# An attention stage on one core, rewritten: 64-row products in banks of their own, centering folded into the weights, another order in the feed-forward loop

**Trace summary.** One profiled execution on the slowest core, in us unless ns is written; L12 is line 12 of the kernel. 1 busy time (PEld: TensorE's weight loads), 2 busy tenths in 40 slices (PEclk: granted clock), 3 DMA queues, 4 the chain that ended last, 5 costly groups with the idle time before them and its releaser, 6 DMA issues. The chain is left out here.

```text
span 2992.2 us, 83210 instructions
## 1 busy us (share of the span) xinstructions
PE 2150.8 (72%) x32398; PEld 1359.8 (45%) x32424; DVE 1887.3 (63%) x3327; ACT 1744.7 (58%) x1972; POOL 238.4 (8%) x168
## 2 busy tenths in 40 slices
PE   2556789847878847879847778978874636777775
PEld 0333644425734425645425554432223425666665
DVE  4455467688556768657669747750006767888887
ACT  2333534356656757657666656759983116777775
POOL 0000000000000000000000000000000003444443
PEclk9778989978989978989979889989997669999999
DMA  5444569877558977458887468874431000000000
GB/s 182 156 151 159 226 234 311 302 242 256 210 194 294 317 251 259 173 219 295 296 279 259 144 239 301 310 252 155 153 113 31 1 0 1 0 0 0 0 0 21
DMA packets 198103, 522.78 MB, mean 175 GB/s; under 512 B 43293, under 2 KB 46493, under 8 KB 189725
## 3 DMA queue, kind: packets, MB, share of 16 engines
q1 hardware_dynamic: 187660, 485.74, 47.5%
q10 hardware_dynamic: 9216, 33.56, 2.9%
q0 software_dynamic: 1072, 1.32, 0.1%
HBM read 348.28 MB, written 173.28 MB: 174 GB/s over the span
## 5 line engine op out<-in xcount | busy, mean ns | idle before, releaser
L586 ACT ACTIVATE y_in<-y_in,bn_scale_shift 128x1024 f32<-128x1024 f32 x448 | 548.4, 1235 | 133.1 <-DMA y_in<-y_scratch 121.9
L628 ACT ACTIVATE row_modes<-ps,layer_params 128x1024 f32<-128x1024 f32 x256 | 285.0, 1113 | 376.0 <-PE ps L482 365.0
L751 DVE STREAM_TRANSPOSE arena<-y_in 128x1024 f32<-128x1024 f32 x256 | 306.0, 1223 | 199.9 <-ACT y_in L578 140.5
L390 PE MATMUL ps<-arena,c_w_forward 32*32 32x512 f32 x4096 | 206.5, 826 | 255.0 <-DVE mode_weights L758 131.0
L482 PEld LDWEIGHTS ps<-c_w_inverse,arena 64*128 64x128 f32 x4096 | 271.3, 202 | 229.7 <-issue 229.7
L476 PE MATMUL ps<-y_in,pointwise_w 64*64 64x512 f32 x2048 | 300.9, 656 | 82.3 <-DVE arena L793 73.6
L482 PE MATMUL ps<-c_w_inverse,arena 64*128 64x128 f32 x4096 | 322.4, 301 | 0.0
L799 DVE BATCH_NORM_STATS2 bn_stats<-row_modes 128x512 f32 (+1 forms) x256 | 172.4, 674 | 235.2 <-ACT row_modes L628 235.2
L793 DVE STREAM_TRANSPOSE arena<-ps 128x512 f32<-128x512 f32 x256 | 248.6, 1043 | 92.9 <-PE ps L461 90.8
L1185 PE MATMUL pm<-w_ffn_centered,message_t 128*64 128x130 f32 x2880 | 187.4, 280 | 117.7 <-ACT message_t L1272 117.7
L1058 POOL TENSOR_TENSOR tokens_normed<-tokens_normed,ffn_bias 128x768 f32<-128x768 f32 x120 | 216.8, 1806 | 516.5 <-DVE tokens_normed L1456 516.5
(11 more groups left out here) (167 smaller groups left out, 3368.3 us busy)
## 6 DMA issues: line engine op xcount, KB each, us to landing
y_in<-y_scratch SPq DMA_DIRECT2D x512, 512.0 KB, 5.1
mode_weights<-in_modew SPq DMA_DIRECT2D x64, 1024.0 KB, 7.3
y_scratch<-row_modes SPq DMA_DIRECT2D x256, 256.0 KB, 4.3
y_scratch<-row_modes SPq DMA_DIRECT2D x512, 128.0 KB, 4.5
y_scratch<-y_in ACTq DMA_DIRECT2D x64, 512.0 KB, 3.6
mode_weights<-x_parts SPq DMA_DIRECT2D x96, 72.0 KB
x_parts<-modes SPq DMA_DIRECT2D x12, 192.0 KB, 2.6
modes<-in_x SPq DMA_DIRECT2D x4, 384.0 KB, 6.4
```

The source lines that it names most:

```text
L390: last = pe.matmul(ps1[cb][32 * j:32 * j + 32, :], C1[row, wh, :], xts[i][row, j * 32:j * 32 + 32, wh, n * 16:n * 16 + 16], start=(wh == 0 ...
L586: act.activation(YC[:, k % 4, :], YC[:, k % 4, :], ACT.Gelu, bias=SS[:, 1:2], scale=SS[:, 0:1]).then_inc(s_hc, 1)
L628: act.activation(YO[k % 4], psY[k % 2][:, :], ACT.Identity, bias=PRM[:, 2:3]).then_inc(s_ye, 1)
L751: dve.transpose(XT[i][:, k * CH:k * CH + CH], YC[:, k % 4, :]).then_inc(s_xt, 1)
```

**Timings so far.**

| what | value |
|---|---|
| time, median of 3 | 2994.94 us (2994.13 to 2998.03) |
| profiled execution, its time / its span | 2994.15 us / 2992.2 us |
| last token tile of the first part on VectorE | at 2236.20 us |
| first row sums of the second part on VectorE | at 2247.99 us |
| attention, VectorE busy, 2254 to 2484 us | 154.70 us of 230 |
| granted TensorE clock, 2254-2262 / 2262-2300 / 2300-2340 / 2340-2380 / 2380-2420 / 2420-2484 | 0.50 / 0.72 / 0.77 / 0.66 / 0.87 / 0.52 |
| feed-forward, 2484 to 2980 us: busy PE / DVE / ACT / POOL | 374.14 / 419.42 / 360.44 / 216.78 us of 496, clock 1.00 |
| hidden layer, first half: 128-row products of 512 columns | 24 records, mean 677 ns, 14.2 us busy |
| elsewhere in this kernel (L551): 64-row products of 512 columns | 512 records, mean 627 ns, 130.8 us busy |

**Task.**

```python
h = L0_tok(x, ...)                            # Fourier layers: unchanged by this change
h = jnp.concatenate([h, txt], axis=1)         # (32, 192, 64)
h = h + attn(_layernorm(h), ...)
h = h + ffn(_layernorm(h), ...)
return h

def attn(x, Wq, Wk, Wv, Wm, W1, W2, g1, b1, g2, b2):
    q, k, v = [(x @ w).reshape(N, L, 8, 8) for w in (Wq, Wk, Wv)]
    Q, K, v = elu(q) + 1.0, elu(k) + 1.0, v / L
    KV = jnp.einsum('nshd,nshv->nhdv', K, v)
    Z = 1.0 / (jnp.einsum('nlhd,nhd->nlh', Q, K.sum(axis=1)) + ATT_EPS)
    msg = (jnp.einsum('nlhd,nhdv,nlh->nlhv', Q, KV, Z) * L).reshape(N, L, C) @ Wm
    msg = _layernorm(msg, g1, b1)
    h = relu(jnp.concatenate([x, msg], axis=-1) @ W1) @ W2
    return x + _layernorm(h, g2, b2)

def step(h):                                  # ffn: 30 times
    h = h + 0.01 * jnp.tanh(h)
    h = _layernorm(h * jax.nn.sigmoid(h), ln_w, ln_b)
    return h @ W.T + b
```

**Patch.** The diff, cut to what changes the work. Text tokens are loaded from the input and not from the scratch tensor; tiles 0 to 15 hold the image tokens of two batch rows each, and tiles 16 to 47 the text of one batch row each. Four more weight transfers are counted (32 for 28). The mean over channels is subtracted by weights multiplied on chip by a centering matrix; gains and biases of the norms go into weights too. Row sums of a stage no longer wait for one another (`settled`). The last two pieces concern the feed-forward loop (the order of ScalarE) and the store of the result.

```diff
-            eng.dma_start(hcat[:, H:H + TXT, :], t["txt"]).then_inc(s_txt, 16)
...
+        ORDER = (2, 3, 4, 5, 0, 1)
...
+            for g in range(2, NG):
+                eng.dma_start(grp(HT, g), t["txt"][(g - 2) * 8:(g - 1) * 8].rearrange("b s c -> s b c")).then_inc(s_ht[g], 16)
+            for g in range(2):
+                for two in range(2):
+                    eng.dma_start(HT[64 * two:64 * two + 64, g * 8:g * 8 + 8, :],
+                                  image(hcat, two)[:, g * 8:g * 8 + 8, :]).then_inc(s_ht[g], 16)
...                                                                          # GpSimd
+            for n, g in enumerate(ORDER):
+                eng.wait_ge(s_xn, n + 1)
+                eng.tensor_tensor(grp(HT, g), grp(HT, g), grp(XN, g), ALU.add).then_inc(s_sk, 1)
+            b2 = GB[:, 0:1, :].broadcast_to((128, 8, C))
+            for n, g in enumerate(ORDER):
+                eng.wait_ge(s_sk, n + 1)
+                eng.tensor_tensor(grp(HT, g), grp(HT, g), b2, ALU.add).then_inc(s_sk, 1)
...
+            for k in range(PARTS):
+                eng.wait_ge(s_xn, NG + (12 * k + 11) // 8 + 1)
+                eng.nop().then_inc(s_r, 1)
+            eng.wait_ge(s_mean, 1)
+            for k in range(PARTS):
+                x = HT[:, k * PT:(k + 1) * PT, :]
+                means = MEAN[:, 1, k * PT:(k + 1) * PT].rearrange("p (t o) -> p t o", o=1).broadcast_to((128, PT, C))
+                eng.wait_ge(s_xn, 2 * NG)
+                eng.tensor_tensor(x, x, means, ALU.add).then_inc(s_back, 1)
...                                                                          # TensorE: products of weights first
+            pe.matmul(PS[0][:, 0:128], WMT[:, :], CEN[:, :], start=True, stop=True)
+            pe.matmul(PS[1][:, 0:1], W1M[0:64, :], COL[0:64, 1:2], start=True, stop=True)
+            pe.matmul(PS[1][0:64, 1:2], CEN[0:64, 0:64], COL[0:64, 2:3], start=True, stop=True).then_inc(s_wp, 1)
+            pe.wait_ge(s_ws, 4)
+            pe.matmul(PS[2][0:64, 0:64], G2C[:, :], CEN[0:64, 0:64], start=True, stop=True)
+            pe.matmul(PS[3][:, 0:128], CEN[:, :], WA[:, :], start=True, stop=True)
+            pe.matmul(PS[4][:, 0:64], LNBR[:, :], WF[0:64, 0:64], start=True, stop=True).then_inc(s_wp, 1)
+            pe.wait_ge(s_ws, 8)
+            pe.matmul(PS[5][:, 0:129], W2T[:, :], R2[:, :], start=True, stop=True).then_inc(s_wp, 1)
...                                                                          # keys and values
+                for kv in range(2):
+                    for i in range(4):
+                        for h in range(2):
+                            row = slice(64 * h, 64 * h + 64)
+                            last = pe.matmul(PS[4 * (u % 2) + 2 * kv + h][:, i * 64:i * 64 + 64], XNT[row, u * 4 + i, :],
+                                             WKV[row, kv * 64:kv * 64 + 64], start=True, stop=True)
+                last.then_inc(s_kv, 1)
...                                                                          # contexts between the queries
+            query(0)
+            query(1)
+            for g in range(2, NG):
+                context(2 * (g - 2))
+                context(2 * (g - 2) + 1)
+                query(g)
...                                                                          # messages, 72 columns
+                        o = PS[2 * (u % 3) + h][:, i * 128:i * 128 + C + 8]
+                        if j >= 16:
+                            last = pe.matmul(o, QT[row, j // 2, :], KVM[row, j - 16, :], start=True, stop=True)
+                        else:
+                            for n in range(2):
+                                last = pe.matmul(o[n * 64:n * 64 + 64, :], QT[row, j // 2, n * 64:n * 64 + 64],
+                                                 KVM[row, 2 * j + n, :], start=True, stop=True)
...
+            for u in range(3):
+                message(u)
+            for u in range(3, NG):
+                turn_message(u - 3)
+                message(u)
+            for g in range(3):
+                turn_message(3 + g)
+                project(2 * g)
+                project(2 * g + 1)
...                                                                          # hidden layer
-                pe.matmul(PS[6 + u % 2][:, :], W1X[:, u % 2, :], pairs(XNT, g), start=True, stop=False)
-                pe.matmul(PS[6 + u % 2][:, :], W1M[:, u % 2, :], pairs(MT, g), start=False, stop=True).then_inc(s_h, 1)
+                for n in range(2):
+                    for h in range(2):
+                        row = slice(64 * h, 64 * h + 64)
+                        last = pe.matmul(PS[2 * (g % 2) + h][:, :], (W1X, W1G)[n][row, :], pairs((XNT, MT)[n], g)[row, :],
+                                         start=(n == 0), stop=(n == 1))
...                                                                          # second weight, in three passes
+            def width(g, columns, o):
+                for j in range(8):
+                    for half in range(2):
+                        last = pe.matmul(o(j)[half * 64:half * 64 + 64, :],
+                                         HIDT[:, j % 2, g * 4 + j // 2, half * 64:half * 64 + 64], W2R[:, columns],
+                                         start=True, stop=True)
+                return last
...
+            for g in range(NG):
+                pe.wait_ge(s_he, 2 * NG if g >= 4 else 2 * g + 2)
+                pe.wait_ge(s_pn, NG)
+                pe.wait_ge(s_pte, NG)
+                width(g, slice(0, 64), spread_bank(g)).then_inc(s_o, 1)
+            for g in range(NG):
+                pe.wait_ge(s_sq[2], g + 1)
+                width(g, slice(64, 128), spread_bank(g)).then_inc(s_og, 1)
+            for g in range(NG):
+                last = width(g, slice(128, 129), lambda j, g=g: PS[3][:, g * 8 + j:g * 8 + j + 1])
+            last.then_inc(s_om, 1)
...                                                                          # VectorE: messages
+                step(dve.tensor_scalar(root, src[:, :, :, C:C + 8], ATT_EPS, None, ALU.add))
+                step(dve.reciprocal(root, root))
+                for h in range(2):
+                    out_ = by_pairs(MS, u)[:, h].rearrange("p i (n d) -> p i n d", d=8)
+                    r = root[:, h].rearrange("p i (n o) -> p i n o", o=1).broadcast_to((128, 4, 8, 8))
+                    dve.scalar_tensor_tensor(out=out_, in0=src[:, h, :, 0:C].rearrange("p i (n d) -> p i n d", d=8),
+                                             scalar=float(L), in1=r, op0=ALU.mult, op1=ALU.mult).then_inc(s_me, 1)
...                                                                          # VectorE: norms 1, 2 and 3
+            roots(1, NATURAL, E)
+            dve.wait_ge(s_mte, NG)
             for g in range(NG):
+                dve.tensor_tensor(grp(MS, g), bank(g), spread(ST[:, 3, :], g), ALU.mult).then_inc(s_pn, 1)
+            dve.wait_ge(s_sk, 2 * NG)
+            settled(dve.tensor_reduce(MEAN[:, 0, g * 8:g * 8 + 8], grp(HT, g), axis=AX.X, op=ALU.add) for g in range(NG))
+            step(dve.tensor_scalar(MEAN[:, 0, :], MEAN[:, 0, :], 1.0 / C, None, ALU.mult))
+            settled(dve.tensor_tensor(grp(HT, g), grp(HT, g), spread(MEAN[:, 0, :], g), ALU.subtract) for g in range(NG))
+            roots(2, NATURAL, E)
...
+            scaled_rows(0)
+            for g in range(1, NG):
+                scaled_rows(g)
+                added_rows(g - 1)
+            added_rows(NG - 1)
+            dve.wait_ge(s_om, 1)
+            step(dve.tensor_tensor(ST[:, 6, :], PS[3][:, 0:NT], ST[:, 3, :], ALU.mult))
+            dve.tensor_tensor(MEAN[:, 1, :], MEAN[:, 0, :], ST[:, 6, :], ALU.add).then_inc(s_mean, 1)
+            roots(3, NATURAL, D)
...                                                                          # feed-forward loop, a slot of ScalarE
                 if this:
                     tanh(m, k)
+                if one:
+                    read_turned(m - 1, (k - 1) % PARTS)
                 if two:
                     mean_square(m - 2, (k - 2) % PARTS)
-                if one:
-                    read_turned(m - 1, (k - 1) % PARTS)
                 if this:
                     gate(m, k)
...                                                                          # end: sums and stores by groups
+            slot(PARTS * ITERS, 0, this=False)
+            finish(0)
+            finish(1)
+            slot(PARTS * ITERS + 1, 1, this=False)
+            for g in range(2, NG):
+                finish(g)
```

More of the change, by code:

```diff
@@ L919, in build_mixer @@
         ST = sb("row_stats", [128, 8, NT])
+        MEAN = sb("token_means", [128, 2, NT])
+        ROOT = sb("message_roots", [128, 2, 2, 4, 8])
         WQ = sb("w_q", [128, 128])
[L921 to L926, removed]
+        WKV = sb("w_kv", [128, 128])
+        WMT = sb("w_m_t", [128, 128])
+        WMC = sb("w_m_centered", [128, 128])
+        W1X = sb("w_1_x", [128, 128])
```

(143 more changed lines are left out.)

292 lines of the change are left out of this document (156 added, 136 removed).

**Effect.** The edit saved 4.9% of the run time.

The changed kernel takes 2847.18 us (median of 4 runs, 2845.71 to 2849.39), the kernel before 2994.53 us (4 runs, 2990.19 to 2998.03). The ratio is 0.9508, with a 95% interval of 0.9495 to 0.9521. The forecast was 2868 us, 2838 to 2902 us.

What follows compares the result with a forecast made beforehand. One chain: attention paced by VectorE where busy and TensorE in between, then the loop, paced by VectorE after the change. Attention minus 85, loop minus 37, end minus 5 make minus 127 us: 2868 us, range 2838 to 2902.

Steps and rivals of the forecast that it cites:

- Loop: Feed-forward loop: with ScalarE's read ahead, VectorE sets the pace and its 0.31 us wait goes in 119 slots, minus 37 us.
- The danger that the forecast named: Reordered loop: mean square lands behind the read, VectorE waits about 1.1 us more a slot, about 3035 us; slower 0.02.
- Messages: Attention: 31 us of messages become about 12 with 8 columns a tile and six rounds, minus 19 us.
- the norm after the projection: Attention: this norm loses row sums, centering and both gain passes, 6 x 0.69 us each, minus 18 us.
- the stretch up to the next row sums on VectorE: Hidden layer: TensorE's stretch, 27.3 us of idle VectorE, halves as 64-row products run side by side, minus 13 us.
- what stands behind it: Behind the hidden layer: 65 us of norms, gains and residual sums become 31, minus 34 us.
- The three passes of the second weight, named as a risk: Behind the hidden layer: many short products at a granted clock near 0.5 to 0.9 could cost twice the figure.
- Keys, queries, contexts: Attention: keys, queries and contexts, interleaved, get shorter, minus 9 us.
- Start: Before the first transpose: more weight transfers and a chain of weight products add 8 us.
- End: Kernel's end: 3.7 us of sums and one store become one or two groups and small stores, minus 5 us.

**Why the prediction was right in its direction and range, and short by 20 us.**

**The main cause.** The change took 147 us off: 51 to 54 us by the order of two instructions of ScalarE in the feed-forward loop, and 87 us between the first row sums and the first slot of the loop, most of it where VectorE's passes followed one another without a gap. The first was isolated: the new order alone, put into the kernel before, took 2943.87 us beside 2997.56. In the second, three pieces were put back one at a time into the changed kernel: the reciprocals over all 64 columns of a tile cost 16 us, the gain and bias passes of two norms 15 us, the 128-row products of the hidden layer 10 us, together 41 us. The rest of those 87 us was read from the two traces and not isolated. What is left of the 147 us, some 7, is the store and a shorter first part, which is within its spread. Behind the second weight VectorE made 72 passes of 128 by 512 before the loop and makes 30 now, 42 fewer (twelve of them gain and bias passes that were among those put back) at 0.61 to 0.73 us from start to start, 26 to 31 us. The centering is in the weights, and GpSimd adds the normed tokens and the bias (6 + 6 passes, 14.8 us) while VectorE does other things.

**Loop: right mechanism, size too small.** The forecast was that ScalarE's wait for the square sums held back the read that TensorE needs, that with the read ahead VectorE would set the pace, and that 0.31 us a slot, 37 us, would go. The pace is VectorE's, but a slot fell by 0.43 us, from 4.13 to 3.70, and from the first slot to the end of the span 53 us went when the new order alone was put into the kernel before. The term was mis-sized because 0.31 us is counted from the end of the record of the nudge (VectorE's addition of 0.01 tanh), 0.96 us after its start, while an instruction that need not wait starts 0.87 us after it. From the nudge to the next instruction the kernel before took 1.26 us and the changed one 0.87: the wait was 0.39 us. The remaining 0.04 us is in the other starts, 0.02 from the scaling to the nudge and 0.02 over the ten small instructions. The Trainium skill (VectorE: DVE Perf Modes, "The DRAIN you can't avoid") says that a next operation that is not held starts before the pipe of the one ahead is empty; the trace agrees, 0.87 us from start to start of a record that is 0.94 us long. The danger that the forecast named, a mean square that comes 1.1 us too late behind the read, did not arise: it is done 0.51 us before VectorE comes to it.

**Messages, both norms, hidden layer, residual: right, 10 us short.** Forecast were 19, 18, 13 and 34 us, 84 in all; the three stretches from the first message to the first slot lost 34.4, 34.3 and 25.3 us, 94 in all. Cut as the forecast cut them, where VectorE ends a piece of its work: the messages went from 31.0 to 9.1 us (minus 22 for minus 19), the norm after the projection from 32.6 to 11.4 us (minus 21 for minus 18, where four times six passes of 0.69 us are 16.6 and not 18), the stretch up to the next row sums on VectorE, which was its wait for the hidden layer, from 27.3 to 14.7 us (minus 12.5 for minus 13), and what stands behind it from 63.7 to 25.4 us (minus 38 for minus 34). Six reciprocals of 64 columns take 0.55 us each where twelve of 256 took 1.75. TensorE's products of the hidden layer went from 23.5 us (2384.77 to 2408.25) to 10.5 us (2344.35 to 2354.85), 13.0 us as forecast, but not for the forecast reason alone: with products of 128 rows put back into the changed kernel they took 20.7 us, so that 10.2 us are the 64-row products side by side and 2.8 us are the clock, which was granted at 0.54 over the first 7 us of them before. That the term fits is in part luck. For products of 64 rows the Trainium skill (TensorEngine Tiling (Array Packing), "Theoretical Speedup") gives up to twice the rate where at most 64 rows are contracted; the trace agrees: 0.86 us a pair, and 1.72 us when the same products were made of 128 rows against padded weights. The three passes of the second weight, named as a risk, stayed in the shadow of VectorE but for 1.35 us, at a clock of 1.00 until 2368 us, where the risk had put 0.5 to 0.9. The third pass, of one column, takes 203 ns a product, that of 64 columns 222; the Trainium skill (TensorEngine Tiling (Array Packing), "Instruction Overhead") says that a product of one column is as long as one of 60, and the trace comes near it.

**Keys, queries, contexts: wrong by 8 us.** Forecast was minus 9 us; it came to minus 0.9, made of plus 7.0 for keys and values and minus 7.9 for queries and contexts. The step that failed took the interleaving for a gain without asking what frees a set of banks. With four banks to a group of keys there are two sets, and the sum that frees a set stands on VectorE behind the clip of the next group, so TensorE and VectorE took turns: 3.68 us of products at a clock of 0.50 and 1.43 us of standing still, 5.11 us a group of eight tiles, where before two groups of four tiles took 2.5 us. With the sum ahead of the clip, as tried in a kernel of its own, a group took 3.41 us: the turns account for 1.7 us of a group, and the small products at the low clock for the rest. But that kernel took 2852.02 us, no less than the changed one, since the messages then fell under the low clock and lost 7.5 us.

**Start: right.** Forecast were 8 us for more transfers and a chain of weight products; it was 7.5. TensorE's first turn before stood at 2270.18 us and not at about 2272. The last transfer landed 24.2 us after the first row sums where it had been 22.2 us, and the products of weights hold the first turn back for 4.3 us more, 2267.93 to 2272.22 us; the last 1.2 us lie between the first turn and the first clip of keys.

**First part: not forecast.** It was 4.3 us shorter in the profiles. Over the eight profiles of this case the first row sums start at 2247.99 and 2246.81 us with the text copy, and at 2243.70, 2247.01, 2246.22, 2244.28, 2243.34 and 2251.68 us without it. That spread covers the difference, so that it cannot be put down to the change.

**End: right in kind, a little too large.** Last scaling to end fell by 6.5 us, but 2.8 us of the sums now stand ahead of the last scaling, so that 3.7 us is what sums and stores by groups brought; forecast were 5.

**What the two parts do to each other.** With the old order of the loop put back into the changed kernel, it took 2907.73 us: 59 us more and not 53. Its loop stayed under a granted clock of 0.50 for 40 us, with five slots of 6.70 us, where the kernel before had 0.97 from 8 us into its loop on. With the new order the clock is at 1.00 from 16 us into the loop on, behind one such slot, and the slots that follow do not hang on TensorE. Why the clock rose so late is open.

**What to carry to other kernels.**

Read a wait from start to start and not from the bracket behind a record: compare the gap with the one that the same pair of instructions leaves when nothing holds it back. In a software pipeline, look for the instruction that an engine is parked on and ask who needs the one behind it; changing their order adds no work and paid 53 us here. And when one resource is given away for another (four banks a group, so two sets for six), look at which instruction frees it and what stands ahead of that on its engine; then time the whole kernel, since a stage that becomes denser or shorter can put the next one under another clock.

**What the runs showed of the hardware that was not expected.**

- A gain in one stage can be lost by the clock in the next. The messages ran at a granted clock of 1.00 in the changed kernel, and at 0.50 for 15 us when the stage of keys ahead of them was 3.4 us shorter. TensorE had been busy 15.1 us of the 18 us before that, at 0.97, against 16.6 of 19 us at 0.89 in the changed kernel.
- In the loop with the old order the clock stayed at 0.50 with TensorE busy 7.02 us of 8 in one window and 6.04 in another, from 2382 to about 2422 us; in the kernel before it rose within 8 us of the loop's start, with TensorE busy 5.30 us of 8 until then. What decides between the two was not tried and stays open.
- In the stage of keys and values 16 products (64 rows, 64 columns out, 128 columns of weights) took 3.68 us at the low clock: half as tall as before, these products were not cheap. Loading their weights kept TensorE as busy as the products themselves did (16.1 us at 258 ns a load, beside 16.8 us); whether the loads set the pace was not tried.
